# First attention with row-tiled score and maximum products, units of half the queries, and two shared PSUM rings

**Profile.** How to read it: one execution, slowest core, us unless ns; L and a number is a source line. 1 busy time by engine, 2 the same in 40 slices (tenths; PEclk the granted TensorE clock), 3 DMA queues, 4 the chain that set the end, 5 groups by cost and what they waited for, 6 DMA issues and landing times. The chain is left out here.

```text
span 1331.8 us, 19444 instructions
## 1 busy us (share of the span) xinstructions
PE 1251.1 (94%) x6688; PEld 838.8 (63%) x6688; DVE 894.3 (67%) x1415; ACT 591.5 (44%) x793; POOL 231.2 (17%) x222
## 2 busy tenths in 40 slices
PE   7999999999999999979999989999999779999997
PEld 6645555545545554357888767888888547666665
DVE  5596877767777875065555576565657477778776
ACT  3306666656555666742222255454544243333332
POOL 3300101010110100023444100000000134444441
PEclk8759999989999999997999999999999999999999
DMA  3000000000000000030111000000000011111100
GB/s 121 1 0 1 1 1 1 1 1 1 1 1 1 1 1 1 1 109 25 38 45 35 13 17 16 0 16 0 4 1 0 29 32 32 39 35 36 39 32 31
DMA packets 20270, 25.44 MB, mean 19 GB/s; under 512 B 6128, under 2 KB 13040, under 8 KB 20208
## 3 DMA queue, kind: packets, MB, share of 16 engines
q1 hardware_dynamic: 20208, 24.56, 6.1%
HBM read 23.51 MB, written 1.05 MB: 18 GB/s over the span
## 5 line engine op out<-in xcount | busy, mean ns | idle before, releaser
L741 DVE TENSOR_REDUCE ac_mxp<-ps 128x1 f32<-128x512 f32 x512 | 346.6, 689 | 103.1 <-PE ps L555 101.9
L717 ACT ACTIVATE ac_p<-ps 128x1024 f32<-128x1024 f32 x256 | 262.2, 1025 | 174.6 <-PE ps L645 174.6
L555 PE MATMUL ps<-a_kk,ac_qa 128*128 128x512 f32 x512 | 241.4, 494 | 1.9 <-ACT ac_qa L692 1.3
L555 PEld LDWEIGHTS ps<-a_kk,ac_qa 128*128 128x128 f32 x512 | 103.0, 201 | 128.3 <-DVE ac_mxp L741 97.7
L1245 ACT ACTIVATE e_hh<-e_hf 128x512 fp32r<-128x512 f32 x102 | 64.5, 632 | 254.7 <-DVE e_hf L1279 145.8
L645 PE MATMUL ps<-ac_qb,a_kk 128*128 128x512 f32 x512 | 168.5, 411 | 6.0 <-POOL a_kk L801 5.8
L595 PE MATMUL ps<-ac_p,ac_vg 128*32 128x256 f32 x2048 | 164.1, 394 | 0.9 <-ACT ac_ot L708 0.5
L1285 DVE TENSOR_TENSOR e_hl<-e_hf,e_hh 128x512 fp32r<-128x512 f32 x96 | 96.0, 1001 | 75.2 <-ACT e_hh L1245 75.2
L645 PEld LDWEIGHTS ps<-ac_qb,a_kk 128*128 128x128 f32 x512 | 94.2, 193 | 27.2 <-issue 17.1
L315 PE MATMUL ps<-h_hi,e_wh 128*128 128x512 f32 x272 | 108.3, 398 | 0.0
L315 PE MATMUL ps<-h_lo,e_wh 128*128 128x512 f32 x272 | 107.9, 397 | 0.0
(11 more groups left out here) (273 smaller groups left out, 2003.7 us busy)
## 6 DMA issues: line engine op xcount, KB each, us to landing
e_raw<-in_experts SPq DMA_DIRECT2D x34, 256.0 KB, 2.6
e_raw<-in_experts SPq DMA_DIRECT2D x17, 384.0 KB, 3.0
mo_w<-in_wmod SPq DMA_DIRECT2D x2, 1536.0 KB, 9.0
x_tok<-in_x SPq DMA_DIRECT2D x2, 512.0 KB, 4.1
out_x<-s_o SPq DMA_DIRECT2D x2, 512.0 KB, 3.1
ap_rk<-in_rep_k SPq DMA_DIRECT2D x1, 512.0 KB, 8.7
b_wraw<-in_wq SPq DMA_DIRECT2D x4, 128.0 KB, 2.2
b_wraw<-in_wk SPq DMA_DIRECT2D x4, 128.0 KB, 2.4
```

What stands on the lines that cost most here:

```text
L555: nc.tensor.matmul(ps[:, banks[n % len(banks)], :], qa[slot][:, j * P:(j + 1) * P], kk[slot][:, h, half * HALF:(half + 1) * HALF], start=T ...
L717: nc.scalar.activation(probs[:, step % SLOTS, 2 * pair:2 * pair + 2, :], ps[:, 2 * pair:2 * pair + 2, :], ACT.Exp, scale=SCALE)\
L741: nc.vector.tensor_reduce(mxp[:, j, h, half:half + 1], ps[:, banks[n % len(banks)], :], AX.X, ALU.max)\
```

**Old kernel.**

- median of three runs: 1333.13 us
- span of the profiled execution: 1331.8 us
- TensorE busy: 1251.1 us (94%)
- VectorE busy: 894.3 us (67%)
- ScalarE busy: 591.5 us (44%)
- GpSimd busy: 231.2 us (17%)
- first exponential after: 100 us of the span
- last steps of the first attention end at about: 557 us of the span

**Reference program.**

```python
q = (X @ Wq).reshape(B, S, N_HEADS, HEAD_DIM).transpose(0, 2, 1, 3)
k = (X @ Wk).reshape(B, S, N_KV_HEADS, HEAD_DIM).transpose(0, 2, 1, 3)
v = (X @ Wv).reshape(B, S, N_KV_HEADS, HEAD_DIM).transpose(0, 2, 1, 3)
k = jnp.repeat(k, num_groups, axis=1)
v = jnp.repeat(v, num_groups, axis=1)
scores = jnp.einsum('bhqd,bhkd->bhqk', q, k) / np.sqrt(HEAD_DIM)
weights = jax.nn.softmax(scores, axis=-1)
out = jnp.einsum('bhqk,bhkd->bhqd', weights, v)
```

**Modification.** The zero tiles `kk` go, with their clearing and copies on GpSimd and the copies of the values. A score product and a maximum product now read only the 32 rows of their head, straight from `krep`. The work is cut into 16 units of 512 queries with 8 steps each, and written out instead of looped. A maximum block is 128 queries by 1024 keys in two banks, by two products, and one reduction of VectorE covers both banks and negates; the second reduction per query half goes. 20 of the 256 such blocks run ahead of the steps, then two per step. Scores and spread queries share one PSUM ring of two slots (of two banks and one), maxima and turned outputs another of two slots of two banks. The exponentials of a step are three instructions (two heads, one, one) where they were two of two heads. The queries with their maxima are spread by 5 products where it took 8.

```diff
-        self.kk = [chip.sb(f"a_kk{i}", [P, GQ, T], F32R, ctx) for i in range(2)]
...
-            for kk in att.kk:
-                nc.gpsimd.memset(kk[:].bitcast(mybir.dt.uint32), 0).then_inc(att.zeroed, 1)
...
-    MAX_BANKS, PVB, TRB = (4, 5), 6, 7
-    FIRST_BANKS = (5, 4, PVB)
+    UNITS, STEPS = KV_HEADS * NH, NJ
+    PAIRS = GQ * NJ // NH
+    LEAD = 4
+    SLOTS, LAG = 4, 2
     SCALE = float(DH) ** -0.5
+    SCORE_BANKS, MAX_BANKS, PVB = (0, 2), (3, 5), 7
+    QA_STEP, QB_STEP, TURN_STEP = 4, 7, 3
...
-                nc.tensor.matmul(ps[:, banks[n % len(banks)], :], qa[slot][:, j * P:(j + 1) * P],
-                                 kk[slot][:, h, half * HALF:(half + 1) * HALF], start=True, stop=True)\
-                    .then_inc(max_mm, 1)
...
-                        for h in (2 * pair, 2 * pair + 1):
-                            last = nc.tensor.matmul(ps[:, h, :], kk[par][:, h, kt * P:(kt + 1) * P],
-                                                    qb[par][:, qh * HALF:(qh + 1) * HALF], start=True, stop=True)
...
-                nc.vector.tensor_reduce(mxp[:, j, h, half:half + 1], ps[:, banks[n % len(banks)], :], AX.X, ALU.max)\
...
+        def group_of(u):
+            return u // NH, u % NH
+        def max_pairs(step):
+            first = PAIRS + LEAD + 2 * step
+            return [x for x in (first, first + 1) if x < UNITS * PAIRS]
+        s_place, s_heads = {}, {}
+        s_last = [0, 0]
+        def s_take(key):
+            n = len(s_place)
+            s_place[key] = n, n % 2, s_last[n % 2]
+            s_last[n % 2] = n + 1
+        s_take(("qa", 0))
+        s_take(("qa", 1))
+        s_take(("qb", 0))
+        for u in range(UNITS):
+            for kt in range(STEPS):
+                if kt == QA_STEP and u + 2 < UNITS:
+                    s_take(("qa", u + 2))
+                if kt == QB_STEP and u + 1 < UNITS:
+                    s_take(("qb", u + 1))
+                s_heads[u, kt] = ((0, 1), (2,), (3,)) if len(s_place) % 2 == 0 else ((0,), (1, 2), (3,))
+                for heads in s_heads[u, kt]:
+                    s_take((u, kt, heads[0]))
+        m_place = {}
+        for x in range(PAIRS + LEAD):
+            m_place[x] = len(m_place)
+        for u in range(UNITS):
+            for kt in range(STEPS):
+                for i, x in enumerate(max_pairs(u * STEPS + kt) or (None,)):
+                    if x is not None:
+                        m_place[x] = len(m_place)
+                    if i == 0 and kt == TURN_STEP and u:
+                        m_place["turn", u - 1] = len(m_place)
+        m_place["turn", UNITS - 1] = len(m_place)
+        def step_heads(u, kt):
+            return s_heads[u, kt]
...
+            def s_bank(key):
+                n, slot, before = s_place[key]
+                if before:
+                    pe.wait_ge(score_free, before)
+                return SCORE_BANKS[slot]
+            def m_bank(key):
+                n = m_place[key]
+                if n >= 2:
+                    pe.wait_ge(max_free, n - 1)
+                return MAX_BANKS[n % 2]
+            def spread_q(u):
+                g, qh = group_of(u)
+                nc.tensor.matmul(ps[:, s_bank(("qa", u)), :], repq_r[:, g % 2, :],
+                                 qT[:, g // 2, qh * HALF:(qh + 1) * HALF], start=True, stop=True)\
+                    .then_inc(score_full, 1)
+            def spread_q_max(u):
+                g, qh = group_of(u)
+                bank = s_bank(("qb", u))
+                pe.wait_ge(m_ready, u + 1)
+                nc.tensor.matmul(ps[:, bank, :], repq_r[:, g % 2, :], qT[:, g // 2, qh * HALF:(qh + 1) * HALF],
+                                 start=True, stop=False)
                 for q in range(4):
+                    last = nc.tensor.matmul(ps[:, bank, q * P:(q + 1) * P], m4[:, u % 2, q, :], id_r[:],
+                                            start=False, stop=(q == 3))
+                last.then_inc(score_full, 1)
+            def max_pair(x):
+                u, p = divmod(x, PAIRS)
+                j, h = divmod(p, GQ)
+                rows = slice(h * QUAD, (h + 1) * QUAD)
+                if p == 0:
+                    pe.wait_ge(score_free, s_place["qa", u][0] + 1)
+                bank = m_bank(x)
+                for half in range(NH):
+                    last = nc.tensor.matmul(ps[:, bank + half, :], qa[rows, u % 2, j * P:(j + 1) * P],
+                                            krep[rows, group_of(u)[0], half * HALF:(half + 1) * HALF],
+                                            start=True, stop=True)
+                last.then_inc(max_full, 1)
+            def scores(u, kt, heads):
+                bank = s_bank((u, kt, heads[0]))
+                if kt == 0 and heads[0] == 0:
+                    pe.wait_ge(score_free, s_place["qb", u][0] + 1)
+                for i, h in enumerate(heads):
+                    rows = slice(h * QUAD, (h + 1) * QUAD)
+                    last = nc.tensor.matmul(ps[:, bank + i, :], krep[rows, group_of(u)[0], kt * P:(kt + 1) * P],
+                                            qb[rows, u % 2, :], start=True, stop=True)
+                last.then_inc(score_full, 1)
+            def values(step, part):
+                if step < 0:
+                    return
+                u, kt = divmod(step, STEPS)
                 if part == 0:
+                    pe.wait_ge(score_free, exps_done(u, kt))
+                    if kt == 0 and u:
+                        pe.wait_ge(o_out, u)
                 cols = slice(part * (HALF // 2), (part + 1) * (HALF // 2))
                 for h in range(GQ):
+                    last = nc.tensor.matmul(ps[h * QUAD:(h + 1) * QUAD, PVB, cols],
+                                            vall[:, group_of(u)[0], kt, :], probs[:, step % SLOTS, h, cols],
+                                            start=(kt == 0 and part == 0), stop=(kt == STEPS - 1),
+                                            skip_group_check=True)
                 if part:
                     last.then_inc(pv_mm, 1)
+            def turn(u):
+                pe.wait_ge(o_out, u + 1)
+                bank = m_bank(("turn", u))
+                for q in range(4):
+                    last = nc.tensor.transpose(ps[:, bank, q * P:(q + 1) * P], ot[:, u % 2, q * P:(q + 1) * P],
+                                               chip.ident[:])
+                last.then_inc(max_full, 1)
...
+            spread_q(0)
+            spread_q(1)
+            for x in range(PAIRS + LEAD):
+                max_pair(x)
+            spread_q_max(0)
+            for u in range(UNITS):
+                for kt in range(STEPS):
+                    step = u * STEPS + kt
+                    pairs, heads = max_pairs(step), step_heads(u, kt)
+                    if kt == QA_STEP and u + 2 < UNITS:
+                        spread_q(u + 2)
+                    if pairs:
+                        max_pair(pairs[0])
+                    if kt == TURN_STEP and u:
+                        turn(u - 1)
+                    if kt == QB_STEP and u + 1 < UNITS:
+                        spread_q_max(u + 1)
+                    scores(u, kt, heads[0])
+                    values(step - LAG, 0)
+                    scores(u, kt, heads[1])
+                    if pairs[1:]:
+                        max_pair(pairs[1])
+                    values(step - LAG, 1)
+                    scores(u, kt, heads[2])
+            for step in range(UNITS * STEPS - LAG, UNITS * STEPS):
                 for part in range(2):
+                    values(step, part)
+            turn(UNITS - 1)
...
+            for u in range(UNITS):
+                for kt in range(STEPS):
+                    step = u * STEPS + kt
+                    if kt == QA_STEP and u + 2 < UNITS:
+                        keep_q(qa, "qa", u + 2)
+                    if kt == QB_STEP and u + 1 < UNITS:
+                        keep_q(qb, "qb", u + 1)
+                    if step >= SLOTS:
+                        act.wait_ge(pv_mm, step - SLOTS + 1)
+                    for heads in step_heads(u, kt):
+                        n, slot, _ = s_place[u, kt, heads[0]]
+                        bank = SCORE_BANKS[slot]
+                        act.wait_ge(score_full, n + 1)
+                        nc.scalar.activation(probs[:, step % SLOTS, heads[0]:heads[-1] + 1, :],
+                                             ps[:, bank:bank + len(heads), :], ACT.Exp, scale=SCALE)\
+                            .then_inc(score_free, 1)
+                    if kt == LAG - 1 and u:
+                        values_out(u - 1)
+            values_out(UNITS - 1)
...
+            def find_max(x):
+                u, p = divmod(x, PAIRS)
+                j, h = divmod(p, GQ)
+                n = m_place[x]
+                bank = MAX_BANKS[n % 2]
+                dve.wait_ge(max_full, n + 1)
+                nc.vector.tensor_reduce(nm[:, u % 2, j, h:h + 1], ps[:, bank:bank + 2, :], AX.XY, ALU.max, negate=True)\
```

(213 more changed lines are left out.)

51 lines of the change are left out of this document (4 added, 47 removed).

**After the run.** New time over old: 1.147, so slower.

The changed kernel takes 1526.32 us (median of four runs, 1523.65 to 1531.55) against 1332.09 us before: a ratio of 1.147, 95% interval 1.1443 to 1.1497. It is 15% slower, where 1253 us was forecast. Beside the first four experiments the kernel before ran seven times, median 1332.6 us: six runs took 1330.27 to 1339.3 us and one, in a slow state, 2872.55 us.

A forecast was written before the change was run, and what follows sets the result against it. TensorE's order was taken to bound steps with maxima, VectorE the maxima ahead. Savings of 51 us there, about 10 in steps without maxima and 19 to 20 ahead: 1333 - 80 = 1253 us, 1215 to 1318 in 8 of 10 cases.

The forecast's parts named there:

- the price of a step with maxima: Attention steps with maxima: 3.1 us each with extras instead of about 3.7; 118 steps take 366 us, saving 51.
- The rival: Steps: TensorE, pausing and filling a quarter of its rows, gets 0.50 clock; about 5.2 us, near 1510 us; slower 0.13.
- the overlap as it was priced: Steps: middle scores, and a score beside a maximum pair, overlap on TensorE, leaving about 2.7 us of it per step.
- The maxima ahead of the steps: Before the steps, bound by VectorE: 24.5 us of reductions replace 44.1, saving 19 to 20 us.
- The two-bank reduction: VectorE's maxima: 1.225 us each, two per step, 2.45 us where four of 0.689 took 2.76.
- the case without overlap: Steps: row tiles run one after another, TensorE keeps 3.6 us per step, only start and tail saved; about 1315 us.
- VectorE's saving: Maxima within the steps: VectorE needs 2.45 us per step where it needed 2.76.
- A small term put at nothing: GpSimd's copies, removed by the change, were said to lie off the path; no saving was counted for them.

The follow-up runs named there:

- the first four experiments: New schedule with 128 rows, 1314.8 us; old schedule with 32 rows, 1519.59, all heads on the same 32 rows, 1679.9, and 64 rows, 1315.35.

**Why the prediction was wrong.**

**The main cause.** The forecast took TensorE's clock to stay at 1.00 in the steps, the stretch in which the attention's scores, exponentials and values are computed. It was 0.50 throughout, in a stretch where TensorE was busy for 346.69 of 350 us, because the score and maximum products contracted only 32 of the array's 128 rows: of all that the change does, this alone moves the clock. With the whole new schedule kept and only the 128 rows put back, the clock was 1.00 and the kernel took 1314.8 us instead of 1526.32. With the old schedule kept and only the rows cut to 32, the clock was 0.50 and the kernel took 1519.59 us instead of about 1332. Putting the full rows back is worth 211 us, cutting them costs 187 us.

**The step that failed.** It is the price of a step with maxima: 3.1 us, 118 times, or 366 us of the sum. A step took 5.34 us, and 118 of them are 630 us; that alone moves the forecast from 1253 to 1517 us. The price took the clock of 1.00 for granted. The price was built from 0.46 us for two score products and 0.57 us for the values, as the profile before had them at a clock of 1.00, and only their overlap was argued about. No stretch of the profile before had products of 32 rows, so nothing in it vouched for that clock. The column tiles of the values could not either, since they contract all 128 rows. At 0.50 the values took 1.01 us. The Trainium skill, page "TensorE: Matmul & The Clock Gate", section on the clock gate, has the clock set by how busy the engine has recently been. Of the time in which matrix instructions are in flight, which is what the profile's busy share counts, the trace does not agree: at 99% busy the clock was 0.50. What it is in the 32 rows that the clock answers to is not shown.

**The rival named the right thing.** The slower way was written down as TensorE, pausing and filling a quarter of its rows, at half its clock, a step of 5.2 us and about 1510 us; a step took 5.34 us and the kernel 1526.32. Slower was given 0.13. Of its two reasons the rows are shown. Pauses are not needed: with all heads on the same 32 rows, so that nothing overlapped and TensorE was busy for 347.84 of 350 us, the clock was 0.50 too (1679.9 us). Full rows are not enough either, even at a full busy share: in the kernel before, while VectorE took the first maxima, TensorE stood at 10.00 of 10 us busy with products of 128 rows, and the clock was 0.50. It got through 18 of them there, between 60 and 70 us, and through 84 products between 530 and 540 us, at 1.00.

**A start at full clock does not help.** Products of the full array right before the steps lifted the clock to 1.00; it was back at 0.50 within 10 us of the first step, and the kernel took 1542.02 us.

**Right: products of different rows overlap.** In the trace a score and a maximum product of different heads start at the same time. Between two kernels in the old schedule that differ only in whether heads use different rows or the same ones, both at 0.50, the difference was 1679.9 - 1519.59 = 160 us. The size at full clock stays open: 3.1 us per step was forecast for 32 rows, and the clock never stayed at 1.00 with them. Tiles of 64 rows, which can overlap less, took 3.47 us per step at full clock, 128 rows without overlap 3.66 us. With 64 rows one kernel ran at both clocks, 6.0 us per step at 0.50 and 3.47 at 1.00. By that factor of 1.7 an estimate puts the 5.34 us of the changed kernel at about 3.1 us at full clock. So nothing here speaks against the overlap as it was priced; the clock was what the price had wrong.

**Right: the start, and only the start.** The maxima ahead of the steps were forecast to save 19 to 20 us; the first exponential came 17.9 us earlier (85.0 against 102.9 us). The two-bank reduction was forecast at 1.225 us and took 1.224. For the case without overlap the forecast was 3.6 us per step and about 1315 us; the new schedule with full rows took 3.66 us and 1314.8. But the steps themselves gained nothing from it: 458.5 against 457.5 us from the first to the last exponential. VectorE's saving of 34 us of busy time (346.6 to 312.6) was off the path that TensorE's order set.

**A small term put at nothing.** GpSimd's copies of the keys were said to lie off the path. In the kernel before, TensorE waited for them twice in the steps, 5.8 us in all, and the change takes that away. It is small beside what the clock cost.

**What to carry to other kernels.**

Where TensorE sets the pace, read its granted clock before pricing a change that makes its products smaller, and ask whether the profile has a stretch of such products at that clock; if it has none, try the tiling alone first, on a few lines, before rebuilding the schedule around it. Zero rows that look like wasted work can be what a full clock rests on: here the zero-padded products of 128 rows took 1314.8 us in the new schedule, those of 32 rows 1526.32. A busy share near 100% does not tell the clock: here 99% went with 0.50 and 98% with 0.99. The two stand in different rows of the profile.

**What the runs showed of the hardware.**

- In this kernel's steps, the granted clock went with the rows that the score and maximum products contract: 1.00 with 128, 0.50 with 32 (in both schedules, overlapping or not), and with 64 mostly 1.00, with more of the stretch at less: 0.96 between 150 and 500 us in the old schedule, where the kernel before had 0.99.
- Full rows did not suffice by themselves: before the steps, with 18 products of 128 rows in 10 us, the clock was 0.50 at a busy share of 100%.
- With 64 rows in the new schedule the same kernel took 1291.99 to 1348.29 us in four runs, at mean clocks of 0.968 to 0.921. The kernel before, on the same chip, varied by 2.6 us in seven. In the run of 1306.24 us the clock rose to 1.00 only 44 us after the first exponential (129 against 85 us) and stayed there to the end of the steps. So the clock that such products get can differ from run to run of one kernel.
- The lower clock also slows instructions that were not changed: the eight value products took 1.01 us of TensorE's order instead of 0.57.
- Left open: which share of the products could be of 32 rows without losing the clock, and whether extra full products between them would hold it and still pay. Neither was tried.
